# Every second low half of the exponentials of batches 12 and 13 formed by VectorE instead of GpSimd

## The edit

The index from which the low halves are shared falls from the first batch of the last block (14) to two batches earlier (12). `low_parts(k)` splits the first k low halves of the program into those of GpSimd and those of VectorE; all waits and both engines' programs follow from it. The odd low halves of batches 12 and 13, eight in all, thus go from GpSimd's program to VectorE's, in the same slots.

```diff
 FILL, FILL_SLOT = 2, SLOTS * BLOCKS + 3 * LAG + 2
+FIRST_SHARED = FIRST_LAST - 2
 PICK_SLOT = 79
...
 def low_parts(k):
-    first = 8 * FIRST_LAST
+    first = 8 * FIRST_SHARED
     late = max(0, k - first) // 2
     return k - late, late
```

## What the kernel has to compute

```python
def _L1_xattn_ref(q, k, v):
    ...
    scale = 1.0 / math.sqrt(ch)
    attn = jnp.einsum('bct,bcs->bts', qh * scale, kh * scale)
    attn = jax.nn.softmax(attn, axis=-1)
    out = jnp.einsum('bts,bcs->bct', attn, vh)
    return out.reshape(bs, width, T)

...
x = x + _L0_xattn_ref(16, 128, 256, L0_xattn_w, L0_xattn_u, _layernorm(x, axis=-1), ctx_2048)
x = x + _L0_ffn_ref(_layernorm(x, axis=-1), L0_ffn_gate_w, L0_ffn_w13, L0_ffn_w2, L0_ffn_sw13, L0_ffn_sw2)
x = x + _L1_xattn_ref(_layernorm(x, axis=-1), ctx_2048, ctx_2048)
x = x + _L1_ffn_ref(_layernorm(x, axis=-1), L1_ffn_weight, L1_ffn_scale)
```

## Baseline

| what | value |
|---|---|
| median of 3 runs | 686.52 us (683.15 to 687.58) |
| the profiled execution's own time, span | 682.57 us, 680.8 us |
| busy: TensorE, VectorE, ScalarE, GpSimd | 85%, 76%, 60%, 64% of the span |
| share of the chain that ended last: TensorE, VectorE, GpSimd, ScalarE | 47%, 21%, 12%, 6% |
| low half on GpSimd (L654), from 575 us on, median | 1156 ns, 32 of them |
| low half on VectorE (L950), median | 692 ns, 8 of them |
| busy from 620 to 630 us: VectorE, ScalarE, GpSimd | 3.92, 9.16, 9.28 us of 10 |

### One profiled run, no edit

How to read it: one execution, slowest core, us unless ns; L and a number is a source line. 1 busy time by engine, 2 the same in 40 slices (tenths; PEclk the granted TensorE clock), 3 DMA queues, 4 the chain that set the end, 5 groups by cost and what they waited for, 6 DMA issues and landing times.

```text
span 680.8 us, 14868 instructions
## 1 busy us (share of the span) xinstructions
PE 579.8 (85%) x5160; PEld 391.8 (58%) x5160; DVE 520.5 (76%) x1156; ACT 411.2 (60%) x842; POOL 435.8 (64%) x464
## 2 busy tenths in 40 slices
PE   0177558999889999988899999999999889978886
PEld 0056436655556665545566666566667667655665
DVE  6875997768998577899877867998768767773664
ACT  3677365454456645435584776475857677849683
POOL 5768698547585534568574677575848667749542
PEclk9988888999999999999999999999999999987899
DMA  6464213332112313231213133233211332321100
GB/s 218 142 196 138 78 57 97 78 109 68 70 32 72 110 35 108 74 120 45 75 52 105 49 95 91 69 89 90 83 44 53 83 96 60 101 64 45 40 10 25
DMA packets 61371, 55.58 MB, mean 82 GB/s; under 512 B 8512, under 2 KB 49472, under 8 KB 61296
## 3 DMA queue, kind: packets, MB, share of 16 engines
q1 hardware_dynamic: 61296, 54.63, 27.0%
HBM read 48.11 MB, written 6.48 MB: 80 GB/s over the span
## 4 chain that ended last, share of the span: by engine, by line
PE 47%; DVE 21%; POOL 12%; issue 10%; ACT 6%; DMA 2%; SPq 1%; POOLq 0%; DVEq 0%; ACTq 0%
PE gate_ps L1157 13%; PE up_ps L1157 11%; POOL pr_lo L654 5%; PE y_ps L1178 4%; PE y_ps L1180 4%; PE y_ps L1179 4%; PE av_ps L1263 3%; DVE gate_ps L896 2%; PE score_ps L1217 2%; POOL h_lo L619 2%; DVE mx L944 2%; PE score_ps L1237 2%; DVE now L1074 2%; DVE th L903 2%; DVE hb L915 2%
## 5 line engine op out<-in xcount | busy, mean ns | idle before, releaser
L654 POOL TENSOR_TENSOR pr_lo<-pr,pr_hi 128x512 f16<-128x512 f32 x120 | 142.7, 1195 | 51.2 <-ACT pr_hi L781 48.6
L619 POOL TENSOR_TENSOR h_lo<-hb,h_hi 128x512 f16<-128x512 f32 (+1 forms) x125 | 126.9, 1016 | 66.1 <-ACT h_hi L730 65.8
L722 ACT ACTIVATE th<-gate_ps 128x512 f32<-128x512 f32 (+1 forms) x125 | 63.5, 508 | 123.7 <-PE gate_ps L1157 116.9
L1178 PE MATMUL y_ps<-w_hi,h_hi 128*128 128x256 f16 x400 | 110.2, 275 | 7.4 <-POOL h_lo L619 7.2
L1180 PE MATMUL y_ps<-w_hi,h_lo 128*128 128x256 f16 x400 | 110.2, 276 | 0.0
L1179 PE MATMUL y_ps<-w_lo,h_hi 128*128 128x256 f16 x400 | 110.1, 275 | 0.0
L1157 PE MATMUL gate_ps<-xT_hi,w_hi 128*128 128x512 f16 (+1 forms) x250 | 85.8, 343 | 16.8 <-DVE th L903 16.6
L944 DVE TENSOR_REDUCE mx<-score_ps 128x2 f32<-128x512 f32 x112 | 76.9, 686 | 26.6 <-PE score_ps L1217 25.7
L896 DVE SCALAR_TENSOR_TENSOR gate_ps<-th,gate_ps 128x512 f32<-128x512 f32 (+1 forms) x110 | 63.7, 579 | 41.3 <-ACT th L722 40.9
L776 ACT ACTIVATE pr<-score_ps 128x512 f32<-128x512 f32 x128 | 75.2, 588 | 25.1 <-PE score_ps L1237 17.8
L1157 PE MATMUL up_ps<-xT_hi,w_hi 128*128 128x512 f16 (+1 forms) x250 | 86.0, 344 | 1.7 <-DVE hb L915 1.5
(11 more groups left out here) (181 smaller groups left out, 1345.2 us busy)
## 6 DMA issues: line engine op xcount, KB each, us to landing
cb<-c_scratch SPq DMA_DIRECT2D x24, 256.0 KB, 3.4
qz<-experts SPq DMA_DIRECT2D x13, 384.0 KB, 3.9
arena<-experts SPq DMA_DIRECT2D x12, 384.0 KB, 3.7
cb<-c_scratch SPq DMA_DIRECT2D x28, 128.0 KB, 3.2
ks<-k_scratch SPq DMA_DIRECT2D x96, 32.0 KB, 1.9
qz<-q_scratch SPq DMA_DIRECT2D x96, 32.0 KB, 1.9
cb<-c_scratch SPq DMA_DIRECT2D x12, 224.0 KB, 3.0
cb<-c_scratch SPq DMA_DIRECT2D x12, 192.0 KB, 2.7
```

The source lines that it names most:

```text
L619: nc.gpsimd.tensor_tensor(h_lo[t % (LAG + 1)][:, 0:tok], hb[t % 2][:, 0:tok], h_hi[t % (LAG + 1)][:, 0:tok], ALU.subtract).then_inc(h_lo_r ...
L654: nc.gpsimd.tensor_tensor(pr_lo[(8 * m + e) % 3][:, :], pr[e % 2][:, :], pr_hi[e % 4][:, :], ALU.subtract).then_inc(pr_lo_ready, 1)
L1178: nc.tensor.matmul(dst, rows_hi, w_hi[:, 2, j, :], start=(j == 0 and b % 2 == 0), stop=False, skip_group_check=True)
```

## Measured

Run time stayed within half a per cent, up by 0.40%.

The kernel takes 687.13 us with the change (median of 20 runs, 684.63 to 689.19) against 684.08 us before (20 runs, 680.46 to 687.58): a ratio of 1.0040, 95% interval 1.0029 to 1.0051, some 2 to 3.5 us slower. The first three runs of the kernel before, with a median of 686.52 us, had shown it slower than the larger sample does.

The account below looks back on a forecast made before the run. The loop over two exponential buffers was taken to set the rate, 2.58 us per pair; +0.7 +0.3 +1.0 less about 1 us gave about +1 us, so 687.3 us, between 683.5 and 690.5 in 8 of 10 cases.

Parts of the forecast that it names:

- no faster pitch: In batches 12 and 13 the exponentials stay at 2.58 us per pair; about 9 us leaving GpSimd turn nearly all into idle time.
- the holds it named: Three places in VectorE's in-order program where a moved low half delays work behind it: +0.7, +0.3 and +1.0 us.
- Batch 13's last maximum: Behind batch 12's first odd low half on VectorE; moves from 613.28 to about 614.15, with ScalarE's shift: some 0.7 us.
- Batch 14's mean: The mean at 619.28 on VectorE, behind batch 12's third low half: about 0.3 us lost.
- Batch 14's maxima: Fifth maximum behind batch 13's last low half, ready about 635.9; four maxima end near 639.2 instead of 638.2: +1.0 us.
- the gain set against the loss: Across batches 12 and 13, earlier values and overlapped waits give back about 1 us.
- a low half that waits for its high half: On in-order VectorE, a low half waiting for ScalarE's high half holds up what stands behind it.
- The strong way to a much slower time: All delays add without return and TensorE's clock drops longer in the tail's stalls: about 692 us; over 1% slower 0.06.
- all three delays: The +0.7, +0.3 and +1.0 us on VectorE at batch 13's last maximum, the mean and batch 14's last four maxima.

## Afterwards

### Why the prediction was right in its direction and short in its size

The forecast was a loss of about 1 us, well within 1%; the measured loss is 3.05 us by the medians (687.13 against 684.08 us, ratio 1.0040, 1.0029 to 1.0051). The time itself, 687.3 us, was met closely, but by luck: its base of 686.52 us, from three runs, was 2.4 us too high, and the step that the change makes was predicted at a third of its size, so that two errors cancelled.

**The main cause** is the place of the eight low halves in VectorE's program. VectorE takes its operations in its program's order: with the change batch 14's fifth maximum, whose scores TensorE had finished by 637.43 us, began only at 640.20, behind a low half for which VectorE had stood still for 2.25 us. In this stretch that order carries the chain: maxima, means, the attention output and the residual of four batches stand between one engine's result and the next engine's start. Six of the eight low halves, of 0.68 to 0.95 us and most of them with a wait for ScalarE, were put ahead of one of them. By the two traces the stretch from batch 12's first low half to batch 14's first exponential grows from 29.02 to 32.72 us, and the rest of the kernel after it not at all (39.67 and 39.59 us). With the same eight subtractions left on VectorE, but put behind what they held up, the stretch takes 28.87 us and the ratio to the kernel before is 0.9977 (0.9961 to 0.9994). That kernel also moves the last step of batch 11 out of the way, so it shows that the order costs the time, and not that the low halves alone do; that step was not moved by itself. TensorE's mean granted clock in the stretch hardly differs between the three kernels (0.83 before, 0.85 with the change, 0.83 with the low halves moved back), so it is not what separates them.

**Right: no faster pitch.** The prediction said that the loop of exponential, high half and GpSimd's even low half sets 2.58 us per pair, and that taking the odd ones off GpSimd would only make it idle. The pair takes 2.58 us before, after, and with the low halves moved back in the order.

**Right in kind: the holds it named.** (Each figure is what was newly lost between two instructions of the chain, counted from batch 12's first low half.) Batch 13's last maximum was put at 0.7 us and lost 1.08: the low half ahead of it took 0.95 us instead of 0.69, while a GpSimd subtraction was in progress when it began. Batch 14's mean was put at 0.3 us and lost 0.28, of which 0.18 reached batch 12's seventh exponential on ScalarE. Batch 14's maxima were put at 1.0 us and cost 0.54, since what feeds them was already late.

**Wrong: two holds that it did not see.** Of the eight low halves it followed what stands behind the first, the third and the last, and not behind the others. The largest lies at batch 12's attention output: batch 12's last low half stands ahead of four small steps of batch 11, these end in a residual update of 1.30 us instead of 0.48 beside a GpSimd low half, and batch 13's first odd low half comes ahead of the attention output too. That output moves from 625.23 to 628.89 us and TensorE waits 1.58 us for it before it may use the accumulator again; 1.28 us are lost between batch 12's seventh exponential and batch 13's fifth. The other lies at batch 15's mean, 0.62 us by batch 13's seventh exponential: 0.32 of it had been lost when batch 14's first maximum began, at 633.27 us, for it had to wait for TensorE, and the rest came with a low half and a maximum ahead of the mean. The GpSimd operation that feeds this mean took 1.04 us instead of 0.54 beside that low half and ended only 0.11 us before the mean began, so how these 0.3 us divide between order and collision stays open.

**Wrong: the gain set against the loss.** About 1 us was taken off for earlier values and overlapped waits. Before the attention output of batch 12 was held up, batch 13's first exponential had gained 0.16 us (1.98 us later than before, where batch 12's last ones were 2.14 later), and nothing else came back. Taken with the measured sizes, which add up by the way they are counted, the five holds come to 1.08 + 0.18 + 1.28 + 0.62 + 0.54 = 3.70 us, with the 0.16 inside the third. The medians give 3.05 us, with an interval of 2 to 3.5; the profiled execution of the kernel before, 682.57 us, was one of its faster ones, and the 0.88 us by which the two executions differ ahead of the change are not counted here.

**Waiting or working?** The prediction spoke of a low half that waits for its high half. With the waits alone in VectorE's program, and GpSimd forming the low halves, the ratio is 1.0010 (0.9993 to 1.0026) and the stretch 30.60 us, 1.58 more; so by the traces the waits are less than half of it. With the subtractions alone, on other data and waiting for nothing, the ratio is 1.0033 (1.0018 to 1.0048); but those collide with GpSimd more than the change does (up to 1.65 us for one). In both kernels TensorE's mean granted clock in the stretch was also lower (0.80 and 0.77, against 0.83 and 0.85 before and with the change). So the exact shares of waiting, own time and collision stay open; they were not tried one by one.

**The strong way to a much slower time did not come.** It supposed that all three delays add up without any return and that TensorE's clock would be lower for longer. The first nearly came true, for hardly anything was returned. The second did not: the mean granted clock in the stretch is 0.83 before and 0.85 after.

### What to carry to other kernels

When work moves to an engine with idle time, ask what stands behind it in that engine's program, not how idle the engine is: VectorE was busy for only 3.92 of 10 us around the fourth block's end, and yet eight operations of 0.69 us cost 3 us, because its gaps were waits inside a chain. Go through every operation that comes directly after a moved one, and every wait that the moved one brings along; three of five were followed here, and the largest was among the other two. If the work must move, look for a place where nothing that others wait for stands behind it; placed in such gaps, with one other step moved out of the way, the same eight subtractions no longer showed in the time (ratio 0.9977, 0.9961 to 0.9994).

### What the runs showed of the hardware

VectorE and GpSimd held each other up when both read two operands from SBUF. The residual update of 128x256 took 0.48 us with GpSimd idle and 1.30 us when it began at 626.78 us, just after a GpSimd low half (626.65 to 627.81): it ended 0.27 us after GpSimd did, whose low half took its usual 1.16 us. A GpSimd power of 128x1 (an operation of two operands that raises one to the other) that began at 634.78 us, just after a VectorE low half at 634.74, took 1.04 us instead of 0.54, while the low half took its usual 0.68. The Trainium skill, "SBUF — State Buffer", section "Who interferes with whom", says that a VectorE instruction with two SBUF inputs contends with a GpSimd instruction that reads SBUF, and that whichever issues first decides who blocks; these traces agree in both directions.
